# Causal latent attention with a mixture of small experts: all weight folding ahead of attention, row sums from a column of ones, exponentials and high parts in two pieces

## The edit

All 16 folds are done before the second score entry of batch 0: fold 0 and 1 in the first phase, folds 2 to 15 after the first two queries, from four staging areas, with two pairs of PSUM banks in turn. The rope part of the query weights is loaded and scaled once for all heads instead of per fold. The high latents get a 65th column of ones, so that the weighing product also yields each row's sum, and the exponentials no longer accumulate it. Each score entry's exponential and high part are made in two pieces (its two tiles, or two halves of its one tile): both exponentials, then both copies, each copy waiting for its own exponential. The accumulators of a head lie in two banks by halves (five and three tiles), shared by both heads of a pair, and are inverted and normalised by halves; the transposes of the sums stand at entries 5 and 7 of the pair instead of 6 and 9. The feed-forward weights are loaded after the last fold.

```diff
-EARLY = 2
-LATE = NH // FOLD - EARLY
+FOLDS = NH // FOLD
+STAGES = 4
 PROJ = QL + KL + ROPE
 AR = RANK + NEXP
 GC = NEXP * RANK // P
@@ -53,16 +53,27 @@
 ENTRIES = [x for a in range(2) for x in [("S", a, tiles) for tiles in TILES] + [("Q", a, ())]]
 NE = len(ENTRIES)
 NS = NE - 2
-HEAD_START, HEAD_END = (0, NE // 2), (NE // 2 - 2, NE - 2)
+ORDER = [i for tiles in TILES for i in tiles]
+HALVES = ((0, 5), (5, 8))
+HALF_START, HALF_END = ((0, 3), (6, 9)), ((2, 4), (8, 10))
+KO = KL + 1
 Q_SLOT = (NE // 2 - 1, NE - 1)
 SLOTS = 3
 LAG = 5
-INVERT_AT, NORM_AT = (9, 2), (10, 3)
-SUMS_AT = {"pe": (6, 9), "act": (6, 8), "dve": (7, 9)}
-FOLD_AT = {"pe": (1, 3), "act": (1, 3), "dve": (2, 4)}
+INVERT_AT, NORM_AT = ((7, 9), (1, 3)), ((8, 10), (2, 4))
+SUMS_AT = {"pe": (5, 7), "act": (5, 7), "dve": (6, 7)}
 FIRST_BANK = (0, 6)
-SUMS_BANK, FOLD_BANK = 7, 6
-EARLY_BANK = 4
+HALF_BANK, SUMS_BANK = (6, 7), 7
+
+
+def fold_bank(u):
+
+    return 2 if u > 1 and u % 2 == 0 else 4
+
+
+def project_bank(j):
+
+    return 4 + (j + 2) % GROUP
...
+def pieces_of(e):
+
+    tiles = tiles_of(e)
+    if len(tiles) == 2:
+        return tiles
+    (i, lo, hi), = tiles
+    return [(i, lo, hi // 2), (i, hi // 2, hi)]
...
+    def fold_staging(area):
+        wqn, wk, wv, wot = carve(area, FOLD * 2 * P, FOLD * KL, FOLD * KL, FOLD * HID)
+        return tiles(wqn, FOLD), tiles(wk, FOLD), tiles(wv, FOLD), tiles(wot, FOLD)
+
+    STAGE = FOLD * (2 * P + 2 * KL + HID)
+    FREE = NT * HID + GROUP * HID * 2 + NT * PROJ + GROUP * 3 * P + 4 * GROUP * (ROPE // 2)
+    staging = [fold_staging(x[:, at:at + STAGE]) for x, at in (
+        (big, FREE), (big, FREE + STAGE), (work, 4 * SEQ), (work, 12 * SEQ))]
+    wqp = work[:, 8 * SEQ:12 * SEQ].rearrange("p (t h c) -> p t h c", t=2, c=KL)
+    assert FREE + 2 * STAGE <= PAIRS * SEQ
...
+    def half_no(b, p, a, h):
+
+        return p * 4 + (b * 4 * PAIRS + 2 * a + h)
+
+    def half_of(h):
+
+        lo, hi = HALVES[h]
+        return ps[:, HALF_BANK[h], 0:(hi - lo) * KO].rearrange("p (i c) -> p i c", i=hi - lo)
...
-        def load_fold(u, staging, loaded):
-            wqn, wk, wqp, wv, wot = staging
-            for dst, src in ((wqn, io["wqn"]), (wk, io["wk"]), (wv, io["wv"]), (wot, io["wot"])):
-                sp.dma_start(dst[:, :, :], src[:, ds(u * FOLD, FOLD), :]).then_inc(loaded, 16)
-            sp.dma_start(wqp[:, :, :, :], io["wqp"][:, :, ds(u * FOLD, FOLD), :]).then_inc(loaded, 16)
+        def load_fold(u):
+            if u >= STAGES:
+                sp.wait_ge(wov_folded, u - STAGES + 1)
+            for dst, src in zip(staging[u % STAGES], (io["wqn"], io["wk"], io["wv"], io["wot"])):
+                sp.dma_start(dst[:, :, :], src[:, u * FOLD:(u + 1) * FOLD, :]).then_inc(fold_loaded[u % STAGES], 16)
...
-        for u in range(EARLY):
-            load_fold(u, early[u], early_loaded)
+        for u in range(2):
+            load_fold(u)
+        sp.dma_start(wqp[:, :, :, :], io["wqp"][:, :, :, :]).then_inc(wqp_loaded, 16)
+        for u in range(2, FOLDS):
+            load_fold(u)
+        sp.wait_ge(a_ak_lo, NT)
+        sp.wait_ge(wov_folded, FOLDS)
         for dst, src in ((wb_raw, io["wb"]), (war_raw, io["war"])):
             sp.dma_start(tiles(dst, KC), by_chunk(src)).then_inc(ffn_w_loaded, 16)
-        sp.wait_ge(a_ak_lo, NT)
-        load_fold(EARLY, late, late_loaded)
         sp.dma_start(tiles(we_raw, GC), by_chunk(io["we"])).then_inc(we_loaded, 16)
...
+            pool.memset(lat_h[:, at, KL:KO], 1.0)
+            pool.tensor_tensor(lat_h[:, at, 0:KL], kk[:, :, 0:KL], one.rearrange("p (j c) -> p j c", j=1)
...
+                fold(0)
+                rope_weights()
             projections(t + 1, 1, xn)
             turned_latents(t, 0)
             query_latents(t + 1, 1)
+            if t == 0:
+                fold(1)
             turned_latents(t + 1, 1)
 
-        def fold_queries(u, staging, bank):
-
+        def rope_weights():
+
+            act.wait_ge(wqp_loaded, 16)
             for t, dst in ((0, wq0h), (1, wq1)):
-                dst = dst[:, ds(u * (FOLD * P), FOLD * P)].rearrange("p (h c) -> p h c", h=FOLD)
+                ins = act.activation(dst.rearrange("p (h c) -> p h c", c=P)[:, :, KL:P], wqp[:, t, :, :], ACT.Copy,
...
+        def fold(u):
+
+            bank = fold_bank(u)
+            act.wait_ge(q_folded, u + 1)
+            for t, dst in ((0, wq0h), (1, wq1)):
+                dst = dst[:, u * FOLD * P:(u + 1) * FOLD * P].rearrange("p (h c) -> p h c", h=FOLD)
                 got = ps[:, bank, t * FOLD * KL:(t + 1) * FOLD * KL].rearrange("p (h c) -> p h c", h=FOLD)
                 act.activation(dst[:, :, 0:KL], got, ACT.Copy, scale=qscale[:, t:t + 1])
-                ins = act.activation(dst[:, :, KL:P], staging[2][:, t, :, :], ACT.Copy, scale=qscale[:, t:t + 1])
-            return ins
-
-        def fold_values(u, bank):
-
-            return act.activation(wov_h[:, ds(u, 1), :], ps[:, bank, :].rearrange("p (o c) -> p o c", o=1),
-                                  ACT.Copy, scale=WSCALE)
+            act.wait_ge(wov_folded, u + 1)
+            act.activation(wov_h[:, u, :], ps[:, bank + 1, :], ACT.Copy, scale=WSCALE).then_inc(fold_hi, 1)
...
-            j, cols = ring_of(e), width_of(e)
+            j = ring_of(e)
             act.wait_ge(max_ready, s_no(b, p, e) + 1)
-            for i, lo, hi in tiles_of(e):
+            for i, lo, hi in pieces_of(e):
                 k = a * NT + i
-                ins = act.activation(scores_of(e)[:, lo:hi], scores_of(e)[:, lo:hi],
-                                     ACT.Exp, bias=nmax[:, k:k + 1], accum_out=rsum[:, a, i:i + 1])
-            ins.then_inc(exp_done, 1)
+                act.activation(scores_of(e)[:, lo:hi], scores_of(e)[:, lo:hi],
+                               ACT.Exp, bias=nmax[:, k:k + 1]).then_inc(exp_done, 1)
             if not (first and b == 0 and a == 0):
                 act.wait_ge(high_turned[j], head_no(b, p, a) * 16)
                 act.wait_ge(parts_turned[j], head_no(b, p, a) * 16)
-            act.wait_ge(exp_done, s_no(b, p, e) + 1)
-            act.activation(parts[j][:, 0:cols], scores_of(e)[:, 0:cols], ACT.Copy,
-                           scale=PSCALE).then_inc(hi_ready, 1)
+            for n, (_, lo, hi) in enumerate(pieces_of(e)):
+                act.wait_ge(exp_done, p * (2 * NS) + (b * 2 * NS * PAIRS + 2 * n_scores(e) + n + 1))
+                ins = act.activation(parts[j][:, lo:hi], scores_of(e)[:, lo:hi], ACT.Copy, scale=PSCALE)
+            ins.then_inc(hi_ready, 1)
...
-        def invert(b, p, a):
-
-            dve.wait_ge(weighed, s_no(b, p, HEAD_END[a]) + 1)
-            dve.reciprocal(rinv[:, a, :], rsum[:, a, :]).then_inc(rinv_ready, 1)
-
-        def normalise(b, p, a):
-
-            n = p * 2 + (a + b * NH)
-            dve.wait_ge(rinv_ready, n + 1)
+        def invert(b, p, a, h):
+
+            lo, hi = HALVES[h]
+            dve.wait_ge(weighed, s_no(b, p, HALF_END[a][h]) + 1)
+            dve.reciprocal(rinv[:, a, lo:hi], half_of(h)[:, :, KL]).then_inc(rinv_ready, 1)
+
+        def normalise(b, p, a, h):
+
+            lo, hi = HALVES[h]
+            dve.wait_ge(rinv_ready, half_no(b, p, a, h) + 1)
             dve.scalar_tensor_tensor(
-                out=on[:, :, a * KL:(a + 1) * KL], in0=ps[:, 6 + a, :].rearrange("p (i c) -> p i c", i=NT), scalar=OSCALE / PSCALE,
-                in1=rinv[:, a, :].rearrange("p (i o) -> p i o", o=1).broadcast_to([P, NT, KL]),
+                out=on[:, lo:hi, a * KL:(a + 1) * KL], in0=half_of(h)[:, :, 0:KL], scalar=OSCALE,
+                in1=rinv[:, a, lo:hi].rearrange("p (i o) -> p i o", o=1).broadcast_to([P, hi - lo, KL]),
                 op0=ALU.mult, op1=ALU.mult).then_inc(o_ready, 1)
...
-                if e == INVERT_AT[1] and not first:
-                    invert(b, p - 1, 1)
-                if e == NORM_AT[1] and not first:
-                    normalise(b, p - 1, 1)
-                if e == INVERT_AT[0]:
-                    invert(b, p, 0)
-                if e == NORM_AT[0]:
-                    normalise(b, p, 0)
+                for h in range(2):
+                    if e == INVERT_AT[1][h] and not first:
+                        invert(b, p - 1, 1, h)
+                    if e == NORM_AT[1][h] and not first:
+                        normalise(b, p - 1, 1, h)
+                    if e == INVERT_AT[0][h]:
+                        invert(b, p, 0, h)
+                    if e == NORM_AT[0][h]:
+                        normalise(b, p, 0, h)
...
+            wqn, wk, wv, wot = staging[u % STAGES]
+            bank = fold_bank(u)
+            if u < 2:
+                pe.wait_ge(a_rms, u + 1)
+            else:
+                pe.wait_ge(fold_lo, max(u - 1, 2))
+            pe.wait_ge(fold_loaded[u % STAGES], (u // STAGES + 1) * 64)
             for t in range(2):
                 for h in range(FOLD):
                     ins = pe.matmul(ps[:, bank, (t * FOLD + h) * KL:(t * FOLD + h + 1) * KL],
```

(149 more changed lines are left out.)

83 lines of the change are left out of this document (28 added, 55 removed).

## What the kernel has to compute

```python
q = _rms_norm(x @ wq_a.T, q_norm_w) @ wq_b.T              # 32 heads of 128 + 64
q_nope, q_pe = (q[..., :QK_NOPE], q[..., QK_NOPE:])
q_pe = _apply_rope(q_pe, cos, sin)
kv = x @ wkv_a.T                                           # latent of 64, rope key of 64
kv_up = _rms_norm(kv_c, kv_norm_w) @ wkv_b.T
k_nope, v = (kv_up[..., :QK_NOPE], kv_up[..., QK_NOPE:])
scores = (einsum('bshd,bthd->bhst', q_nope, k_nope) + einsum('bshd,btd->bhst', q_pe, k_pe)) * scale
scores = where(causal, scores, finfo.min)
out = einsum('bhst,bthd->bshd', softmax(scores), v).reshape(b, s, NH * V_DIM) @ wo.T
...
x = x + _layernorm(attn(_layernorm(x)))
x = x + _layernorm(ffn(_layernorm(x)))
```

## Baseline

| | |
|---|---|
| time, three runs | 1551.18, 1552.01, 1559.9 us; median 1552.01 |
| the profiled execution | 1564.35 us, span 1562.6 us |
| busy: PE, PEld | 1283.7 us (82%), 772.3 us (49%) |
| busy: DVE, ACT, POOL | 1114.2 us (71%), 983.6 us (63%), 774.9 us (50%) |
| ACT busy, tenths in 40 slices of 39 us | 5677677777777778411125688888888888731111 |
| DMA engines busy, tenths in the same slices | 5587878787777779730011487878777877961000 |
| mean granted TensorE clock | 0.935 |
| DMA transposes | 640, 3.2 us from issue to landing |
| ACT, busy in 1000 to 1040 us / 1200 to 1240 us | 31.82 us / 34.34 us |
| PE, the same stretches | 34.91 us / 33.56 us |
| POOL operations of the query rotation, mean | L511 2.355, L512 2.358, L514 2.345, L516 1.896, L518 2.127 us |

### Profiler output for the unedited kernel

One profiled execution on the slowest core, in us unless ns is written; L12 is line 12 of the kernel. 1 busy time (PEld: TensorE's weight loads), 2 busy tenths in 40 slices (PEclk: granted clock), 3 DMA queues, 4 the chain that ended last, 5 costly groups with the idle time before them and its releaser, 6 DMA issues.

```text
span 1562.6 us, 35876 instructions
## 1 busy us (share of the span) xinstructions
PE 1283.7 (82%) x12848; PEld 772.3 (49%) x12848; DVE 1114.2 (71%) x1856; ACT 983.6 (63%) x1931; POOL 774.9 (50%) x408
## 2 busy tenths in 40 slices
PE   6677777888777778789997788888888888889996
PEld 4344444455444445445545355555545554554553
DVE  6677777777788778535558678778887888735555
ACT  5677777677777778411125688888888888731111
POOL 3367777766566666201001467667776767600000
PEclk9799998888899999899998899999999999999998
DMA  5587878787777779730011487878777877961000
GB/s 177 138 146 152 184 152 175 142 181 148 148 155 155 155 150 151 123 146 1 14 68 35 79 158 143 154 138 159 151 153 137 160 144 146 154 160 47 14 13 27
DMA packets 635622, 196.65 MB, mean 126 GB/s; under 512 B 613040, under 2 KB 622384, under 8 KB 634800
## 3 DMA queue, kind: packets, MB, share of 16 engines
q1 hardware_dynamic: 635568, 195.95, 60.7%
HBM read 37.36 MB, written 7.50 MB: 29 GB/s over the span
## 4 chain that ended last, share of the span: by engine, by line
issue 30%; PE 29%; DVE 16%; ACT 11%; SPq 8%; POOL 3%; DMA 3%; DVEq 0%; ACTq 0%; POOLq 0%
DVE nmax L945 6%; PE ps L1270 6%; ACT ps L711 5%; ACT work L718 4%; PE ps L1255 4%; SPq L375 4%; PE ps L1259 4%; PE ps L1258 4%; SPq L372 3%; DVE work L1001 3%; DMA big<-in_wqp 2%; PE ps L1301 2%; PE ps L1167 2%; PE ps L1303 2%; PE ps L1302 2%
## 5 line engine op out<-in xcount | busy, mean ns | idle before, releaser
L945 DVE TENSOR_REDUCE nmax<-ps 128x1 f32<-128x1024 f32 (+7 forms) x512 | 367.5, 749 | 173.4 <-PE ps L1259 172.8
L711 ACT ACTIVATE ps<-ps,nmax 128x1024 f32<-128x1024 f32 (+7 forms) x512 | 365.5, 715 | 165.0 <-DVE nmax L945 164.6
L1001 DVE SCALAR_TENSOR_TENSOR work<-ps,work 128x1024 f16<-128x1024 f32 (+1 forms) x320 | 356.8, 1115 | 49.4 <-ACT work L718 42.8
L511 POOL TENSOR_TENSOR work<-work,sin_d 64x1024 f32<-64x1024 f32 x62 | 146.0, 2355 | 356.9 <-DVE work L965 315.3
L718 ACT ACTIVATE work<-ps 128x1024 f16<-128x1024 f32 (+1 forms) x320 | 300.1, 938 | 36.2 <-ACT ps L711 0.4
L1255 PE MATMUL ps<-akT,work 128*128 128x512 f16 (+3 forms) x768 | 258.9, 337 | 46.7 <-DVE work L1001 37.1
L1258 PE MATMUL ps<-akT,work 128*128 128x512 f16 (+3 forms) x768 | 258.2, 336 | 0.0
L1259 PE MATMUL ps<-akT,work 128*128 128x512 f16 (+3 forms) x768 | 258.0, 336 | 0.0
L1301 PE MATMUL ps<-lat,work 128*128 128x64 f16 x2304 | 240.9, 195 | 15.4 <-DMA work<-work 4.9
L1302 PE MATMUL ps<-lat,work 128*128 128x64 f16 x2304 | 240.9, 195 | 0.0
L1303 PE MATMUL ps<-lat,work 128*128 128x64 f16 x2304 | 240.9, 195 | 0.0
(11 more groups left out here) (161 smaller groups left out, 2155.0 us busy)
## 6 DMA issues: line engine op xcount, KB each, us to landing
work<-work SPq DMA_TRANSPOSE x640, 3.2
big<-in_wot SPq DMA_DIRECT2D x14, 512.0 KB, 4.4
big<-in_x SPq DMA_DIRECT2D x4, 1024.0 KB, 6.5
work<-in_x SPq DMA_DIRECT2D x8, 512.0 KB, 5.2
work<-split_weights SPq DMA_DIRECT2D x2, 2048.0 KB, 13.7
out<-work SPq DMA_DIRECT2D x8, 512.0 KB, 2.8
big<-in_wqn SPq DMA_DIRECT2D x14, 256.0 KB, 2.8
work<-split_weights SPq DMA_DIRECT2D x2, 1184.0 KB, 8.3
```

The lines of the kernel that those rows point to most:

```text
L711: ins = act.activation(scores_of(e)[:, lo:hi], scores_of(e)[:, lo:hi], ACT.Exp, bias=nmax[:, k:k + 1], accum_out=rsum[:, a, i:i + 1])
L945: ins = dve.tensor_reduce(nmax[:, k:k + 1], scores_of(e)[:, lo:hi], AX_X, ALU.max, negate=True)
L1001: dve.scalar_tensor_tensor(out=parts[j][:, cols:2 * cols], in0=scores_of(e)[:, 0:cols], scalar=PSCALE, in1=parts[j][:, 0:cols], op0=ALU.mu ...
```

## Forecast, written ahead of the run

The prediction took attention as bound by loops through several engines, not one engine, at about 15.4 us a head. From 1552 us it took 51 for attention and 30 net for folding: 1471, said as 1475 us, range 1435 to 1525.

## On the chip

The edit cost 2.7% of the run time.

The changed kernel took 1598.24 us (median of 4 runs, 1588.07 to 1601.83) against 1555.03 us for the kernel before, run beside it: a ratio of 1.0266, 95% interval 1.0207 to 1.0324. It is slower by 43 us, where 1475 us was forecast.

The account below looks back on a forecast made before the run.

Parts of the forecast that it names:

- 0.8 us gained per head: Attention: less ScalarE work, 0.8 us of it in the PSUM slots' loop, shortens each head by 0.8 us, 51 us over 64.
- The rival that the forecast named: Loads at 7 us a fold cost 100 us; shared banks and earlier transposes eat ScalarE's gain: near 1572 us; slower, chance 0.05.
- slow loads: Ahead of attention: loads taking 7 us a fold would cost 100 us.
- ScalarE's saving: Attention: without eight accumulator reads and the copies' waits for the last exponential, ScalarE has 1.5 to 2 us less per head.
- The floor: Attention: the loop of the query buffer keeps a head from falling below near 14 us.
- query loop: Attention: query buffer from ScalarE's copy through the exchange to five GpSimd operations, about 11.6 us in all, and back.
- both loops: Attention: the PSUM slot's loop and the query buffer's loop, both called nearly closed within a head of about 15.4 us.
- slot loop: Attention: one PSUM slot goes through scores, maximum, exponential with copy, and low part twice per head.
- Folding: Batch 0 loses about 80 us of folds, some 50 us are added ahead of attention: net 30 us gained.
- The 80 us: Attention of batch 0: 13 folds inside it cost about 80 us by the busy slices (585 against 505 us), and go.
- The 50 us: Ahead of attention: 14 folds, ten with loads waiting for staging at 4.6 us each, add some 50 us in all.

## Afterwards

### Why the prediction was wrong

**The main cause.** The change moves one short instruction into a bad place in a queue. ScalarE's copy of the second half of the turned sums, 0.6 us, stands behind a whole score entry of the second head, while VectorE's low part of the same sums stands ahead of the row maxima of the next entry. Once per pair VectorE stood 1.7 us for that copy (50.8 us in 30 times), and TensorE 2.8 us for VectorE. With that copy queued one entry earlier and nothing else altered, the changed kernel took 1496.5 us instead of 1598.2, 3.8% less than the kernel before instead of 2.7% more. With the new places of the sums alone put into the kernel before, it took 1647.4 us instead of 1556.0. With the folding ahead of attention alone put into the kernel before, it took 1512.5 us: the rest of the change turned that gain of 44 us into a loss of 43. So the places of the sums, by themselves, turn a gain into a loss.

**The step that failed: 0.8 us gained per head, 51 us over 64 heads.** The prediction took this gain from shorter ScalarE work. It noted that the transposes of the sums now stand ahead of the next head's scores and share a bank, and let that only eat into the gain. It did not follow the copy and the low part of the sums through the two queues. Before, ScalarE's copies stood one entry ahead of VectorE's use, at entries 6 and 8 against 7 and 9; after, at 5 and 7 against 6 and 7: the second has no entry between. In the trace, a pair of batch 1 went from 31.5 to 34.1 us, 38 us more for 30 heads, where the prediction had it fall by 1.6 us.

The gain would have failed without the stall too. With the folding alone moved, ScalarE's work as before, the 30 heads of batch 1 took 466.4 us. With the new accumulators and no accumulator reads besides, one piece for each entry, and the sums' copy early, they took 462.2 us, 0.14 us less per head; in both, a pair that nothing disturbed took 30.5 us.

**The size of such a stall.** 1.7 us of VectorE in each of 30 pairs are 51 us, and the run without the stall gained 102. Some 15 us of these lie in the folding stretch of the profiled executions, at another clock, as told in the last section; attention took 94 us less (44.6 us in the 30 heads of batch 0, 49.9 in those of batch 1). That is still more than the stall's own length, and the trace shows two things that lengthen it. Other engines stand behind it in turn: TensorE's wait ended only when VectorE's low part was done, then came the weighing, and only then the scores that VectorE needed, for which it stood another 0.96 us. And TensorE's granted clock after its wait of 2.77 us was 0.50, 1.2 GHz of 2.4: 24 weighing matmuls took 1.5 us instead of 0.9, and the scores behind them 2.3 us instead of 1.6. With the copy queued earlier it stood 0.92 us in this place, and the clock behind that was 1.00. Over attention of batch 1 the clock was 0.93 in the changed kernel and 0.99 with the copy earlier, and TensorE was busy 407.9 and 381.0 us in its 30 heads. How the loss divides between the two was not measured. The Trainium skill, in "TensorE: Matmul & The Clock Gate", Part 1, says that "the default state is throttled, and activity releases the throttle"; the 0.50 behind the wait agrees.

**The rival that the forecast named.** It had the shared accumulator banks and the earlier transposes eat ScalarE's gain, together with slow loads. The places of the sums were the right suspect, though as a loss of their own and not as a gain eaten up. The shared bank was not needed: the kernel before, with an accumulator bank for each head and the new places, lost 91 us. The slow loads did not come: a load of 0.5 MB took 4.7 to 5.0 us to land.

**ScalarE's saving.** The prediction had 1.5 to 2 us less per head, with 1.05 us for two exponentials without the accumulator reads. From the first exponential of entry (6, 0) to the copy there were 1.16 us after, 1.56 before; a copy in two pieces took 1.08 us instead of 1.02. From the first exponential to the end of the copy that is 0.34 us less for an entry of two tiles, 0.2 and 0.1 us for those of one, about 1.3 us a head. But ScalarE was not what a head waited for: in the head from which the prediction was read it was busy 13.7 of 15.4 us, so it stood still for 1.7 us and not for little over 1, and where nothing disturbed them the pairs took 30.5 us with and without the saving. The pieces alone gave nothing that can be measured: with the sums' copy early, the kernel took 1496.5 us with them and 1499.6 us without.

**The floor.** The prediction put the query loop's floor near 14 us a head. With the sums' copy early a head that nothing disturbed took 15.1 or 15.4 us, and ScalarE waited for GpSimd at 54 of 62 query copies, 1.05 and 0.30 us in turn in such a pair. With VectorE's half of the query exchange moved ahead of the row maxima besides, that wait was gone in batch 1, but a pair still took 30.2 us instead of 30.5. By the waits it was then held by the PSUM slots: TensorE's query waits for the low part of entry (5, 1). The prediction named both loops, but counted time saved on ScalarE as time saved in the head. That the slot loop is what holds the 30.2 us is argued from the waits; no run shortened it.

**Folding.** The term was 80 us removed from batch 0, 50 us added ahead of attention, net 30. Folding ahead of attention, put alone into the kernel before, gained 44 us: the first head came 50.5 us later, and batch 0 behind it took 94 us less. The 80 us was too low by 14. The busy slices, each 39 us long, gave 9 of them away: by the query copies the two batches differed by 88.7 us before. The difference of the batches is not the whole either, as batch 1, which never had folds, took 6 us less as well; why stays open. The pairs held 14 folds and not 13, which enters no sum. The 50 us was right in size, but for a wrong reason. It was worked out as ten loads at 4.6 us each. Windows of the changed kernel while it folds (length, busy times of PE, PEld, DVE, ACT, POOL, then PEclk, DMA share, GB/s):

```profile
60.00:70.00 10.00, 10.00 (x35) 5.50 (x31) 3.43 (x9) 3.57 (x9) 0.00 (x0) 0.53 0.85 274
70.00:80.00 10.00, 10.00 (x31) 4.89 (x31) 3.62 (x8) 3.07 (x8) 0.00 (x0) 0.50 0.81 241
80.00:90.00 10.00, 10.00 (x36) 6.24 (x36) 4.20 (x9) 3.34 (x9) 0.00 (x0) 0.50 0.80 243
90.00:100.00 10.00, 10.00 (x32) 5.05 (x29) 2.95 (x7) 3.36 (x9) 0.00 (x0) 0.50 0.22 69
```

TensorE is busy all the time at half its clock. It did not wait for the loads; the queue of the loads waited for it, to have the staging free (waits of the load queue, 40 to 100 us; L367 issues the loads, L1246 is the last product of a fold):

```profile
SPq L367 <- PE ps L1246: 32.0, 10, 15.0
```

### What to carry to other kernels

When an instruction is moved in one in-order queue, follow the value it makes: give its producer at least one unit of work ahead of its consumer on every engine that passes it on, and look at what stands behind the consumer while it waits. A stall of 1.7 us per round cost 3.1 us per round here, with the engines lined up behind it and TensorE's clock down after it. Before a shorter instruction is counted as gain, name the loop that sets the pace and the next one behind it; here a round stayed at 30.5 us with ScalarE's work shortened, and came to 30.2 us with GpSimd's wait taken away.

### What the hardware showed that was not expected

The folding stretch, 14 folds of float32 matmuls, ran at either level of TensorE's clock in different executions of nearly the same program. In the profiled execution of the kernel with the sums' copy early, which has the same instructions up to there, the same stretch reads:

```profile
60.00:70.00 10.00, 8.76 (x55) 5.07 (x55) 6.25 (x13) 4.89 (x12) 0.00 (x0) 1.00 0.90 307
70.00:80.00 10.00, 8.71 (x51) 4.80 (x52) 5.25 (x12) 5.22 (x14) 0.00 (x0) 1.00 1.05 383
```

The first query copy inside attention came at 93.11 us there, against 107.9 to 108.9 us in the five profiled executions of kernels with this stretch at 0.50. That is 15 us, about 1% of the kernel. The times of that kernel lie apart in the same way: 1487.9 and 1488.5 us, 1504.5 and 1512.0 us; so do those of the kernel without the pieces, 1491.4 and 1492.3 us, 1507.0 and 1509.7 us (the last is its profiled execution, with this stretch at 0.50). Whether the clock of this stretch is all of that spread was not measured. By the windows above TensorE had been busy without a gap for 40 us at 0.53 and then 0.50, which is against the sentence quoted above from the Trainium skill, "TensorE: Matmul & The Clock Gate", Part 1; for this stretch the measurement decides. What decides the level here stays open.
